# Attention on a sparse graph: turned probabilities as the loaded matrix, V's parts as the stream

**Trace summary.** How to read it: one execution, slowest core, us unless ns; L and a number is a source line. 1 busy time by engine, 2 the same in 40 slices (tenths; PEclk the granted TensorE clock), 3 DMA queues, 4 the chain that set the end, 5 groups by cost and what they waited for, 6 DMA issues and landing times. The chain is left out here.

```text
span 945.7 us, 19245 instructions
## 1 busy us (share of the span) xinstructions
PE 913.4 (97%) x6507; PEld 663.1 (70%) x6507; DVE 814.0 (86%) x1523; ACT 712.9 (75%) x1544; POOL 517.2 (55%) x798
## 2 busy tenths in 40 slices
PE   4859999999999999999999999999999999999997
PEld 3326777777777777777777777777777777777776
DVE  4899889889988888898898988888888988998863
ACT  4457778777777877777877777877777877777786
POOL 1117656556566466565565565664665655656444
PEclk9999999999999999999999999999999999999999
DMA  9569999999999999999999999999999999999856
GB/s 309 193 229 234 262 264 250 251 251 247 278 264 253 267 267 280 256 264 267 263 285 274 275 252 266 268 249 279 269 260 269 243 277 242 276 252 272 160 102 114
DMA packets 328752, 237.24 MB, mean 251 GB/s; under 512 B 306256, under 2 KB 315600, under 8 KB 316368
## 3 DMA queue, kind: packets, MB, share of 16 engines
q1 hardware_dynamic: 328656, 236.04, 101.7%
HBM read 157.35 MB, written 3.15 MB: 170 GB/s over the span
## 5 line engine op out<-in xcount | busy, mean ns | idle before, releaser
L363 POOL TENSOR_TENSOR planes<-probs,planes 128x256 f16<-128x256 f32 x576 | 416.1, 744 | 362.1 <-ACT planes L545 362.1
L707 DVE CUSTOM_DVE_ANT_0 probs<-ps_scores,adj_in,s_unscale 128x1024 f32<-128x1024 f32 x288 | 368.4, 1279 | 18.5 <-issue 0.9
L553 ACT ACTIVATE probs<-probs,exp_bias 128x1024 f32<-128x1024 f32 x288 | 331.9, 1152 | 15.9 <-DVE exp_bias L721 15.9
L534 ACT CAST pt_hi<-ps_pt 128x512 f16<-128x512 f32 x288 | 167.9, 583 | 183.3 <-PE ps_pt L433 181.8
L727 DVE TENSOR_TENSOR pt_lo<-ps_pt,pt_hi 128x512 f16<-128x512 f32 x288 | 197.6, 686 | 86.3 <-ACT pt_hi L534 85.4
L417 PE MATMUL ps_scores<-ut_hi,h_hi 128*128 128x512 f16 x576 | 219.0, 380 | 17.4 <-DVE unit_max L707 12.5
L419 PE MATMUL ps_scores<-ut_hi,h_lo 128*128 128x512 f16 x576 | 219.0, 380 | 0.0
L418 PE MATMUL ps_scores<-ut_lo,h_hi 128*128 128x512 f16 x576 | 218.8, 380 | 0.0
L690 DVE TENSOR_SCALAR adj_in<-adj_in 128x1024 f32<-128x1024 int32 x288 | 216.2, 751 | 0.0
L545 ACT CAST planes<-probs 128x256 f16<-128x256 f32 x576 | 203.3, 404 | 0.1
L433 PEld LDWEIGHTS ps_pt<-ident,probs 128*128 128x128 f32 x1152 | 144.2, 141 | 53.4 <-issue 0.7
(11 more groups left out here) (67 smaller groups left out, 667.9 us busy)
## 6 DMA issues: line engine op xcount, KB each, us to landing
adj_in<-adj SPq DMA_DIRECT2D x96, 1536.0 KB, 7.3
planes_t<-planes SPq DMA_TRANSPOSE x288, 6.5
x_in<-x SPq DMA_DIRECT2D x6, 512.0 KB, 4.0
probs<-v SPq DMA_DIRECT2D x6, 512.0 KB, 6.7
y<-out_sb SPq DMA_DIRECT2D x24, 128.0 KB, 3.0
w_sb<-w SPq DMA_DIRECT2D x1, 64.0 KB, 3.5
```

The costliest lines, as they stand in the source:

```text
L363: last = nc.gpsimd.tensor_tensor(planes[:, s, 1, :, b, :], p, planes[:, s, 0, :, b, :], ALU.subtract)
L553: nc.scalar.activation(piece, piece, ACT.Exp, bias=exp_bias[:, b:b + 1], scale=1.0, accum_out=unit_sum[:, b, u:u + 1]).then_inc(exp_done[b ...
L707: nc.vector.tensor_tensor_reduce(out=probs[:, slot[j, b, u], :], in0=ps_scores[:, n % 2, :], in1=adj_in[:, n // ADJ_UNITS % ADJ_RING, n % ...
```

**Starting point.**

- median of 3 runs: 948.72 us (947.9 to 948.79)
- the profiled execution: 947.57 us, span 945.7 us
- mean granted TensorE clock: 0.996 of full speed (2.4 GHz)
- TensorE matmul (PE): 913.4 us, 97% of the span, 6507 instructions
- TensorE load (PEld, overlaps PE): 663.1 us, 70%, 6507 instructions
- VectorE (DVE): 814.0 us, 86%
- ScalarE (ACT): 712.9 us, 75%
- GpSimd (POOL): 517.2 us, 55%

**Task.**

```python
def reference(x, adj, L0_gnn_input, L0_gnn_weight):      # x, input: 6144 x 128 float32; adj: 6144 x 6144 int32
    h = jnp.maximum(_layernorm(x, axis=-1), 0.0)
    anchor_adj = jnp.einsum('md,de,ne->mn', h, weight, input)
    scores = jnp.where(adj > 0, anchor_adj, NEG_PAD)
    atten = jax.nn.softmax(scores / TEMPERATURE, axis=1)  # TEMPERATURE = 0.07
    return x + atten @ input
```

**Modification.** In the products with V the operands change places: a 128 x 128 part of the turned probabilities is loaded, for each of the two blocks, and V streams. V's high and low parts now lie side by side in `v_pair`, so the high probabilities meet both in one product of 256 columns, and the low probabilities meet the high part in one of 128 columns. A part of 128 keys takes four products (two of 256 and two of 128 columns) where it took three of 256. The result has rows on the partitions, in two halves that are still to be added. ScalarE's copy and TensorE's turn of the result are gone; VectorE's `finish` now makes four sums in place of two, straight from PSUM, and V's scale is multiplied into the inverse of the row sums. `finish` stands one step earlier than before, and the inverse of the first block's sum two steps later.

```diff
-    COPY = PV_DMA + PER_UNIT * UNITS + 1
-    TURN_OUT = COPY + 2
-    FINISH = TURN_OUT + 1
+    FINISH = PV_DMA + PER_UNIT * UNITS + 3
...
-        v_hi = sb("v_hi", [P, N], F16)
-        v_lo = sb("v_lo", [P, N], F16)
+        v_pair = sb("v_pair", [P, N // P, 2, P], F16)
...
-                    v = slice(ch * P, (ch + 1) * P)
-                    hi, lo = high[:, s, c, :], low[:, s, c, :]
-                    acc = ps_out[:, j % 2, 0, :]
-                    nc.tensor.matmul(acc, v_hi[:, v], hi, start=(p == first_of[j] and c == 0), stop=False)
-                    nc.tensor.matmul(acc, v_lo[:, v], hi, start=False, stop=False)
-                    last = nc.tensor.matmul(acc, v_hi[:, v], lo, start=False,
-                                            stop=(p == last_of[j] and c == CH_TILE - 1))
+                    for b in range(2):
+                        rows_of = slice(b * P, (b + 1) * P)
+                        acc = ps_out[:, j % 2, b, :]
+                        first = p == first_of[j] and c == 0 and b == 0
+                        final = p == last_of[j] and c == CH_TILE - 1 and b == 1
+                        nc.tensor.matmul(acc, high[:, s, c, rows_of], v_pair[:, ch].rearrange("p h d -> p (h d)"),
+                                         start=first, stop=False)
+                        last = nc.tensor.matmul(acc[:, :D], low[:, s, c, rows_of], v_pair[:, ch, 0, :],
+                                                start=False, stop=final)
...
-            def turn_out(j):
-                pe.wait_ge(out_t_copied, j + 1)
-                for b in range(2):
-                    last = nc.tensor.transpose(ps_out[:, j % 2, 1, b * P:(b + 1) * P], out_t[:, b * P:(b + 1) * P],
-                                               ident[:])
-                last.then_inc(out_turned, 1)
...
-            def copy_out_t(j):
-                act.wait_ge(pv_done, last_of[j] + 1)
-                if j >= 1:
-                    act.wait_ge(out_turned, j)
-                nc.scalar.activation(out_t[:], ps_out[:, j % 2, 0, :], ACT.Copy, scale=v_unscale[:, 0:1]
-                                     ).then_inc(out_t_copied, 1)
...
-                nc.vector.reciprocal(inv_sum[:, j % 2, b:b + 1], row_sum[:, b:b + 1]).then_inc(inv_ready, 1)
+                nc.vector.reciprocal(plain_inv[:, b:b + 1], row_sum[:, b:b + 1]).then_inc(inverse_ready, 1)
+                dve.wait_ge(inverse_ready, 2 * j + b + 1)
+                nc.vector.tensor_scalar(inv_sum[:, j % 2, b:b + 1], plain_inv[:, b:b + 1], v_unscale[:, 0:1], None,
+                                        ALU.mult).then_inc(inv_ready, 1)
 
             def finish(j):
-                dve.wait_ge(out_turned, j + 1)
+
+                dve.wait_ge(pv_done, last_of[j] + 1)
                 dve.wait_ge(inv_ready, 2 * j + 2)
                 if j >= 1:
                     dve.wait_ge(out_stored, 16 * j)
                 for b in range(2):
                     last = nc.vector.scalar_tensor_tensor(
-                        out=out_sb[:, b, :], in0=ps_out[:, j % 2, 1, b * P:(b + 1) * P],
-                        scalar=inv_sum[:, j % 2, b:b + 1], in1=x_pair(j)[:, b, :], op0=ALU.mult, op1=ALU.add)
+                        out=half_out[:, b, :], in0=ps_out[:, j % 2, b, D:], scalar=inv_sum[:, j % 2, b:b + 1],
+                        in1=x_pair(j)[:, b, :], op0=ALU.mult, op1=ALU.add)
+                last.then_inc(half_ready, 1)
+                dve.wait_ge(half_ready, j + 1)
+                for b in range(2):
+                    last = nc.vector.scalar_tensor_tensor(
+                        out=out_sb[:, b, :], in0=ps_out[:, j % 2, b, :D], scalar=inv_sum[:, j % 2, b:b + 1],
+                        in1=half_out[:, b, :], op0=ALU.mult, op1=ALU.add)
                 last.then_inc(out_ready, 1)
...
-                for jj, _ in at(G, EXP_A + PER_UNIT * (UNITS - 1) + 2, 1, 1):
+                for jj, _ in at(G, EXP_A + PER_UNIT * UNITS, 1, 1):
                     invert_sum(jj, 0)
```

More of the change, by code:

```diff
@@ L171, in gnn_attention @@
         inv_sum = sb("inv_sum", [P, 2, 2], F32)
-        out_t = sb("out_t", [P, 2 * P], F32)
+        plain_inv = sb("plain_inv", [P, 2], F32)
+        half_out = sb("half_out", [P, 2, D], F32)
         out_sb = sb("out_sb", [P, 2, D], F32)
@@ L221, in gnn_attention @@
         inv_ready = sem("inv_ready")
-        out_t_copied = sem("out_t_copied")
-        out_turned = sem("out_turned")
+        half_ready = sem("half_ready")
+        inverse_ready = sem("inverse_ready")
         out_ready = sem("out_ready")
@@ L230, in gnn_attention, with v_chunks @@
         v_stage = probs[:, V_SLOT:V_SLOT + UNITS, :].rearrange("p u n -> p (u n)")
+        def v_chunks(cols):
+            return v_stage[:, cols].rearrange("p (c d) -> p c d", d=P)
         def blocks_of(rows):
@@ L510, in _ @@
                             multiply_tile(jj, u, a)
-                for jj, _ in at(G, TURN_OUT, 1, 1):
-                    turn_out(jj)
                 if g == Q_TURN and j + 1 < PAIRS:
@@ L580, in split_v @@
                 cols = slice(u * UNIT, (u + 1) * UNIT)
-                nc.scalar.activation(v_hi[:, cols], v_stage[:, cols], ACT.Copy, scale=scale[:, 0:1]
+                chunks = slice(u * UNIT // P, (u + 1) * UNIT // P)
+                nc.scalar.activation(v_pair[:, chunks, 0, :], v_chunks(cols), ACT.Copy, scale=scale[:, 0:1]
                                      ).then_inc(v_hi_done, 1)
@@ L608, in _ @@
                             plane_hi(jj, u, a)
-                for jj, _ in at(G, COPY, 1, 1):
-                    copy_out_t(jj)
                 if g == Q_SCALE and j + 1 < PAIRS:
@@ L680, in split_v @@
                 cols = slice(u * UNIT, (u + 1) * UNIT)
+                chunks = slice(u * UNIT // P, (u + 1) * UNIT // P)
                 dve.wait_ge(v_hi_done, u + 1)
-                nc.vector.scalar_tensor_tensor(out=v_lo[:, cols], in0=v_stage[:, cols], scalar=scale[:, 0:1],
-                                               in1=v_hi[:, cols], op0=ALU.mult, op1=ALU.subtract
+                nc.vector.scalar_tensor_tensor(out=v_pair[:, chunks, 1, :], in0=v_chunks(cols), scalar=scale[:, 0:1],
+                                               in1=v_pair[:, chunks, 0, :], op0=ALU.mult, op1=ALU.subtract
                                                ).then_inc(v_lo_done, 1)
```

**Predicted.** TensorE, at 97% of the span, was taken to set the end: +3 us for fourth instructions, 5.2 us less for the turn, up to 1 us of waits gone, VectorE's additions hidden, end even. Net -3 us: 946 us, range 941 to 1004.

**After the run.** Slower: a run takes 2.0% more time than it did.

The kernel after takes 967.37 us (966.94 to 967.61) against 948.75 us for the kernel before, a ratio of 1.0197 (95% interval 1.018 to 1.0213): 18.6 us slower.

A forecast was written before the change was run, and what follows sets the result against it.

The forecast's parts named there:

- The forecast's case for a slower kernel: TensorE: loads don't hide behind 128 columns; at 98 ns +99 us, about 1044; at 65 ns +23, about 968; slower 0.45.
- Columns set TensorE's pace, and the loads hide behind 128 columns: TensorE's products with V: 768 columns per part before and after; 128 columns take about 0.055 us if the matrix load hides.
- The feared other side: TensorE's short products: matrix loads not hidden, +99 us at 98 ns each or +23 us at 65 ns; slower 0.45.
- Net gain about 3 us: Whole kernel: fourth instruction +3 us, turn gone 5.2 us with up to 1 us of waits, end about even; 946 us.
- 3 us more on TensorE for a fourth instruction: TensorE's products with V: about 1 ns more on each of 2304 row halves, +3 us.
- 5.2 us less for the turn that is gone: TensorE's turn of the result: 24 x 2 x 0.108 = 5.2 us saved.
- up to 1 us of waits: TensorE: waits ahead of the result's turn, up to 1 us, go with it.
- the end about even: End of the kernel: two more sums replace copy and turn, about even in time.
- The two terms on TensorE: TensorE: +3 us for the fourth instruction on 2304 row halves, and 5.2 us saved on the result's turn.
- VectorE's extra work of some 20 us fits into its idle time: VectorE: two more sums per pair, 24 x 0.61 = 15 us, plus small ones, some 20 us, within its 14% idle time.
- That TensorE runs without gaps: TensorE's steady stretch: products start one behind the other without gaps, 97% of the span, so its own stream sets the end.
- A bound for the spacing: TensorE's float16 loads: no more than 98 - (141 - 108) = 65 ns between starts, perhaps much less.

**Why the prediction was wrong.**

The kernel became 18.6 us slower (948.75 to 967.37 us) where 946 us was forecast. The main cause is a wait that the forecast didn't look at: in each pair ScalarE's first exponential stands still for 3.2 us until VectorE has summed up the last pair's partial sums. The change moved that sum two steps later and behind four final sums in the same step. With the partial sums in two buffers, so that ScalarE need not wait and every engine's order of work stays the same, the kernel took 945.5 us; with the sum put back to its old place, 945.5 us; with it only put ahead of the four final sums, 945.4 us.

The forecast's case for a slower kernel, loads that show behind short products, was priced at about 968 us with 65 ns between starts. That lies next to the measured 967.4 us, and the measured time lies inside the forecast's range, which reached up for that case; both are coincidence, as the loads did not show and another wait made the loss.

Step by step:

- *Columns set TensorE's pace, and the loads hide behind 128 columns.* Right. A product of 256 and one of 128 columns together take 0.165 us, although the load that starts with the short one is recorded for 98 ns. The Trainium skill, "TensorE: Matmul & The Clock Gate", section "Wait — 56ns, not 53.3ns?", puts the warm spacing at N / 2.4 GHz + about 2.5 ns, which gives an estimate of 55.8 + 109.2 = 165.0 ns for the two; the trace agrees, at a mean granted clock of 0.998. The same page's section "Back-to-back issue gap" has about 81 ns for a product of 128 columns in a stream with loads; here, with a short product behind each long one, the trace shows 55 ns, and the measurement decides. The feared other side, loads that show, didn't come.
- *Net gain about 3 us (3 us more on TensorE for a fourth instruction, 5.2 us less for the turn that is gone, up to 1 us of waits, the end about even).* Right in size: with the new wait removed the kernel is 3.1 us faster than before (948.67 to 945.5 us in the same comparison, ratio 0.9969 or less, intervals up to 0.9982). The period from pair to pair fell from 36.94 to 36.84 us, which gives 2.3 us of it over 23 periods, and the end is 0.4 us shorter. The two terms on TensorE were not run one by one.
- *VectorE's extra work of some 20 us fits into its idle time.* The total was somewhat low: VectorE's busy time rose by 27.3 us (814.0 to 841.3). It did fit: with two buffers the same work, in the same order, cost no time that shows. But it was costed only as a total, and this is the step that failed. What counted was where in VectorE's order the work stands, and who waits for what stands behind it. The diff showed both: the first block's sum two steps later, and the final sums one step earlier, which puts them into the same step, ahead of that sum. ScalarE's exponential waits for the sum because it overwrites the sum's inputs. The forecast put this wait at nothing; it measured 3.2 us in each pair, and 0.97 us of each came out in the time.
- *That TensorE runs without gaps.* True of the kernel before, no longer of the kernel after. ScalarE's delay passes on to the split of a turned tile (its cast to the high float16 part), from there to VectorE, which waits 0.92 us for it, and to the mask behind it, and TensorE stands idle for 0.79 us for the scores' buffer. This comes once in each pair but the first, 23 times. By starts TensorE loses a little more, 0.95 us, as the idle time is counted only from the end of the last product's record. The period from pair to pair is 37.81 us, and 36.84 us in the kernel with two buffers for the partial sums, where ScalarE does not wait: 0.97 us for each of 23 pairs, 22.3 us. Measured: 967.4 - 945.5 = 21.9 us. While ScalarE stood idle for 3.25 us, from 499.0 to 502.25, a tile turned at 501.5 to 502.1 stood behind the exponential in its order and was cast only at 504.0. The Trainium skill, "TensorE: Matmul & The Clock Gate", section "Architectural detail: the array is 16× 32×32, not 1× 128×128", calls ScalarE's queue a strict FIFO, and the trace agrees.

The cause is a meeting of two moves. In the kernel before, with only the sum moved two steps later, ScalarE waited about 2.1 us in each pair and the time stayed the same (948.1 us, ratio 0.9994, interval 0.9985 to 1.0004): ScalarE's later waits for turned tiles shrank by nearly as much (45.0 of 48.2 us in all). In the new kernel with the sum ahead of the final sums the wait was 2.1 us as well, and free; the 1.2 us of the four final sums lift it to 3.2 us. Laid over the kernel with two buffers, the new kernel has the exponential 3.3 us later, the second split 1.7 us, VectorE's mask 1.2 us and TensorE's scores 0.95 us. So idle time on ScalarE, VectorE and TensorE takes up about 2.4 us on the way, and what is longer reaches TensorE. That this limit holds for other lengths is an estimate from one stretch of the traces; no run put a wait between 2.1 and 3.2 us.

**What to carry to other kernels.**

When a diff moves a small task in an engine's order, ask who waits for it, also because of a buffer that it frees, and what now stands ahead of it; the busy share of the engine says nothing about that. A wait costs nothing only as far as idle time on the way from that engine to the one that sets the pace takes it up: here 2.1 us cost nothing and 3.2 us cost 0.97 us in each pair. A new wait in the list of waits is judged by whether an old one on the same engine shrank by about as much: where the new wait came to 48.2 us in all and the old one shrank by 45.0 us, the time stayed the same; where it came to 73.5 us and the old one was 48.9 us shorter than without the wait, the kernel lost 21.9 us.

**What was not expected of the hardware.**

A float16 matrix of 128 x 128 loads wholly behind a product of 128 columns: products start 0.055 us behind a short one although each load is recorded for 98 ns. A bound for the spacing, worked out ahead from the float32 turns, whose starts are 108 ns apart although each load is recorded for 141 ns, was 65 ns; the spacing measured here lies below it.
